# VectorE subtracts for a group of split tiles one group sooner (LAG 2 to 1)

**Profile.** One profiled execution on the slowest core, in us unless ns is written; L12 is line 12 of the kernel. 1 busy time (PEld: TensorE's weight loads), 2 busy tenths in 40 slices (PEclk: granted clock), 3 DMA queues, 4 the chain that ended last, 5 costly groups with the idle time before them and its releaser, 6 DMA issues.

```text
span 1602.3 us, 15424 instructions
## 1 busy us (share of the span) xinstructions
PE 1472.6 (92%) x4564; PEld 841.5 (53%) x4564; DVE 1430.1 (89%) x1096; ACT 487.8 (30%) x515; POOL 1013.9 (63%) x642
## 2 busy tenths in 40 slices
PE   0168999999999999999999999999999999999999
PEld 0034555565555555565555655555555655556555
DVE  0157999989999899999999899998999899998995
ACT  0012333333333333233333323333333332323232
POOL 7778888888888778686868868686786830000000
PEclk9979999999999999999999999999999999999999
DMA  3576878967777767676786777767766666785520
GB/s 96 111 174 158 191 173 193 219 157 171 171 170 165 186 169 167 164 169 154 173 188 171 165 169 161 179 163 174 178 162 171 154 169 160 177 201 133 118 59 0
DMA packets 113401, 255.68 MB, mean 160 GB/s; under 512 B 23862, under 2 KB 54303, under 8 KB 113346
## 3 DMA queue, kind: packets, MB, share of 16 engines
q1 hardware_dynamic: 92912, 249.68, 63.1%
q0 software_dynamic: 20416, 5.43, 4.0%
q10 hardware_dynamic: 18, 0.01, 0.0%
HBM read 236.40 MB, written 18.62 MB: 159 GB/s over the span
## 4 chain that ended last, share of the span: by engine, by line
PE 67%; DVE 18%; issue 8%; POOL 2%; DMA 2%; SPq 1%; ACT 0%; DVEq 0%; POOLq 0%; ACTq 0%
PE acc L759 39%; DVE prod L551 9%; PE acc L769 9%; PE acc L765 8%; PE acc L766 8%; DVE low L562 6%; POOL emb L370 2%; PE ps_m L793 2%; DMA shift_x<-x_dram 1%; DVE cur L608 1%; SPq L246 1%; PE ps_m L783 1%; PE ps_m L785 1%; DVE cur L613 1%; PE ps_m L800 0%
## 5 line engine op out<-in xcount | busy, mean ns | idle before, releaser
L370 POOL DMA_INDIRECT emb<-in_tbl,ids_now x624 | 1005.5, 1611 | 282.2 <-issue 187.1
L759 PE MATMUL acc<-prod,w_sb 128*128 128x512 f32 (+1 forms) x2048 | 939.5, 596 | 30.3 <-DVE prod L545 15.5
L551 DVE TENSOR_TENSOR prod<-tile_x,tile_h 128x1280 f32<-128x1280 f32 x512 | 737.3, 1483 | 59.5 <-PE acc L769 34.4
L485 ACT ACTIVATE high<-prod 128x1024 fp32r<-128x1024 f32 (+2 forms) x320 | 365.8, 1143 | 963.7 <-PE acc L769 679.7
L759 PEld LDWEIGHTS acc<-prod,w_sb 128*128 128x128 f32 (+1 forms) x2048 | 387.8, 191 | 399.5 <-issue 358.7
L562 DVE TENSOR_TENSOR low<-prod,high 128x1024 fp32r<-128x1024 f32 (+2 forms) x320 | 423.3, 1323 | 1.5 <-ACT high L485 1.5
L765 PE MATMUL acc<-high,w_high 128*128 128x512 f32 (+1 forms) x704 | 407.1, 578 | 0.0
L545 DVE TENSOR_TENSOR prod<-shift_x 117x2048 f32<-117x2048 f32 (+1 forms) x128 | 258.1, 2017 | 90.5 <-DMA shift_x<-x_dram 63.3
L766 PE MATMUL acc<-high,w_low 128*128 128x512 f32 (+1 forms) x704 | 277.5, 394 | 0.0
L769 PE MATMUL acc<-low,w_high 128*128 128x512 f32 (+1 forms) x704 | 223.5, 406 | 43.5 <-DVE low L562 42.8
L765 PEld LDWEIGHTS acc<-high,w_high 128*128 128x128 f32 (+1 forms) x704 | 133.5, 190 | 94.6 <-issue 73.1
(11 more groups left out here) (49 smaller groups left out, 188.7 us busy)
## 6 DMA issues: line engine op xcount, KB each, us to landing
tile_x<-x_dram SPq DMA_DIRECT2D x160, 512.0 KB, 8.5
shift_x<-x_dram SPq DMA_DIRECT2D x465, 156.0 KB
tile_h<-h_dram SPq DMA_DIRECT2D x128, 512.0 KB, 11.0
emb<-in_tbl,ids_now POOLq DMA_INDIRECT x624, 2.3
h_dram<-next_h SPq DMA_DIRECT2D x32, 256.0 KB, 5.6
x_dram<-emb_t SPq DMA_DIRECT2D x30, 256.0 KB, 2.5
shift_x<-x_dram SPq DMA_DIRECT2D x30, 78.0 KB
x_dram<-emb_t SPq DMA_DIRECT2D x32, 56.0 KB, 2.2
```

What stands on the lines that cost most here:

```text
L370: nc.gpsimd.indirect_dma_start(out=emb[:, p, f * DIM:(f + 1) * DIM], out_offset=None, in_=tables[f], in_offset=bass.IndirectOffsetOnAxis(a ...
L485: nc.scalar.activation(high[0:rows, part, 0:slab.split, :], prod[0:rows, slot, tiles, :], ACT.Copy).then_inc(high_made, 1)
L551: last = nc.vector.tensor_tensor(prod[:, slot, :, piece:piece + PIECE], tiles[:, :, cols], h[:, u:u + 1, cols].broadcast_to([PART, XT, PIE ...
L759: last = nc.tensor.matmul(acc, w, prod[0:rows, slot, c, :], start=slab.first and c == 0, stop=slab.last and not slab.split and c == many - 1)
```

**Old kernel.**

| | before |
|---|---|
| time, median of 3 (lowest to highest) | 1608.24 us (1606.85 to 1610.12) |
| profiled execution, its time | 1604.09 us |
| profiled execution, its span | 1602.3 us |
| PE busy | 1472.6 us, 92% |
| DVE busy | 1430.1 us, 89% |
| ACT busy | 487.8 us, 30% |
| chain that ended last, largest shares | PE 67%, DVE 18%, issue 8% |

**Computes.**

```python
e = jnp.stack([tbl_0[ids[:, 0]], ..., tbl_38[ids[:, 38]]], axis=1)      # 2048 x 39 x 16
z0 = einsum('bid,bjd->bdij', e, e).reshape(B, D, 39 * 39)
cur0 = relu(einsum('bdk,kl->bld', z0, W0))                               # 128 channels
next_h, direct0 = split(cur0, 2, axis=1)
z1 = einsum('bid,bjd->bdij', e, next_h).reshape(B, D, 39 * 64)
cur1 = relu(einsum('bdk,kl->bld', z1, W1))                               # 128 channels
z = sum(concatenate([direct0, cur1], axis=1), axis=-1)
h = relu(concatenate([z, dense_ctx], axis=1) @ W_top1 + b_top1)
h = relu(h @ W_top2 + b_top2)
y = h @ W_top3
```

**Patch.** Behind the products of slab i, DVE now subtracts for slab i - 1 and no longer for slab i - 2. Products, matmuls, buffers and transfers stay as they are, and so does ACT's order.

```diff
-SLOTS, HIGHS, LAG = 4, 2, 2
+SLOTS, HIGHS, LAG = 4, 2, 1
```

**Forecast.** The prediction took PE to bound the steady part, with DVE close behind. From 1608.2 us it took 24 us of steady waits for low and 3 us at the ends: about 1581 us, range 1570 to 1597 us.

**Outcome.** Change in run time: +3.2%.

| | before | after |
|---|---|---|
| time, median (lowest to highest) | 1609.18 us (1606.85 to 1610.82) | 1674.24 us (1647.51 to 1678.00) |
| profiled execution, its time | 1604.09 us | 1676.83 us |
| PE idle ahead of a matmul with low | 42.8 us | 5.6 us |
| PE idle ahead of the loop's transposes, for gathers | not listed | 110.0 us |
| POOL busy | 1013.9 us | 1260.6 us |

The kernel became slower: ratio 1.032, 95% interval 1.027 to 1.038. The four executions of after lie apart (1676.83, 1647.51, 1678.00 and 1671.64 us); the ratio rests on the second and the last, because the comparison leaves out executions over 1.5% above the fastest.

The account below looks back on a forecast made before the run.

Parts of the forecast that it names:

- PE bounds the kernel, DVE close behind: In the kernel's steady part PE sets the time, with DVE close behind it.
- PE's steady waits for low: PE's waits ahead of matmuls with low, 250 to 1550 us: 23.9 us in 27 waits, expected to vanish, minus 24 us.
- some 3 us at the ends: Saving counted from PE's waits for low at the start and the end of the execution: 3 us.
- 3 of 19: Of some 19 us of PE's waits for low at start and end, 3 counted as saved; DVE itself waits for transfers.
- The change adds and removes no work: Each subtraction only moves ahead of one slab's products (2.89 us in layer 1); no work is added or removed.
- DVE has time to spare: DVE can stand behind ACT's rounding when far ahead: it already waits for PE before layer 0's products, 26.2 us in 13 waits.
- The strongest way to slower: Stalls on high take DVE's layer 0 lead; PE waits 1.5 us in each of 31 half blocks: about 1630 us; slower, chance 0.08.

**Why the prediction was wrong.**

The forecast was 1581 us, faster with chance 0.84; the kernel took 1674.24 us and was slower. The main cause is that gathers, POOL's indirect transfers of embedding rows for a later block, were held on POOL, ten of them for 26.7 to 76.8 us, so that PE stood in front of the transposes that need their rows: 110.0 us in the profile after. With the gathers of 13 of the 16 blocks left out the same kernel took 1559.22 us. With all gathers kept and one 0.28 us addition of 64 partitions on DVE replaced by one of 128 partitions, it took 1554.63 us, and PE no longer waited for gathers in the loop.

- **PE bounds the kernel, DVE close behind.** Right for the kernel before, and for the changed kernel without its gathers: PE was busy for 94% of that span.
- **PE's steady waits for low, what rounding leaves of a product and DVE computes, vanish, minus 24 us, and some 3 us at the ends.** The mechanism was right and the term was too small. Without gathers the change is worth 48.4 us (1607.57 against 1559.22). Of 42.8 us between the two profiles' spans 1603.3 and 1560.5, PE's idle time ahead of the matmuls with low gave 37 (43.7 to 6.3). That includes the waits in the first blocks, of which the forecast counted 3 of 19. The busy time of PE itself also fell by 13 us (1472.9 to 1459.7), while the weight loads of these matmuls waited 65 us less for low (77.4 to 12.0): a wait of a weight load that overlaps a matmul is not in PE's idle time. These figures overlap and are not to be added.
- **The change adds and removes no work, so the time is what PE, DVE and ACT gain and lose.** This is the step that failed. POOL's gathers stand in the sum at nothing, and no reason is given. In the kernel before they did cost nothing, although nine were held there for 12.0 to 23.9 us: with the gathers of 13 blocks left out, its time stayed the same (ratio 0.999). In the changed kernel the same gathers cost 110.0 us of PE's time in the profile, and 115 us between the medians with and without them (1674.24 - 1559.22).
- **DVE has time to spare, as it already waits for PE in the same places.** True of DVE, but these stops were also where gathers got in. Each block has one short addition of 64 partitions, and before, in the loop, a stop of DVE for PE followed it: 3.5 us in every other block, some 0.6 us in the others. The gathers begun during it took at most 2.7 us. In the first block no stop followed, and there the gather took 23.9 us. The change puts a subtraction, that for slab 10, between the products of slabs 11 and 12, where nothing stood. In the profile after, six blocks had no stop left while a gather was let in at the addition, and the next gather was held for 26.7 to 48.1 us; three had a stop of 2.9 us, and there it took 0.94 us. With a wait added on DVE that made such a stop in every other block, the same contrast came out: 0.94 to 0.95 us in the six blocks with the stop, 26.7 to 42.5 us in the six without. These compare blocks within a trace; no run adds the stop in every block.
- **The strongest way to slower: stalls behind ACT's rounding, 1630 us.** Not the cause. The profile after does show 125.1 us of DVE waiting for ACT, but without gathers 19.8 us are left.

The accounts agree. Between the profiled spans of before and after the kernel lost 72.7 us (1602.3 to 1675.0): 42.8 us saved by LAG 1, as between the two kernels without gathers, and 110.0 us of PE waiting for gathers make a loss of 67.2 us. The remaining 5.5 us are not assigned. Some of it can be the clock: in PE's longest wait, 275.65 to 330.45 us, it ran nothing and the granted clock was 0.53 of 2.4 GHz in the mean, near the lower level of 1.2 GHz. From 330.45 to 337 us it was 0.77, and from 337 to 360 us, with PE busy throughout, 1.00 again.

The Trainium skill, page "SBUF — State Buffer", section "Who interferes with whom", says that VectorE and GpSimd share one pair of SBUF ports, and that an instruction of VectorE with two SBUF inputs contends with one of GpSimd that reads SBUF. The trace agrees for the gathers, which read their row numbers from SBUF, in so far as held ones ended when DVE stopped (six of ten, 0.8 us after the stop began) or ran L608, an addition of 1.2 us with one input in PSUM (four, 0.9 us after it began). The Trainium skill, same page, section "SBUF: two separate sides", says that whoever starts first has the pair for the whole instruction while the other blocks. By that a gather would get in at the next end of a DVE instruction, as those of 1.1 us did here; but ten were blocked for 26.7 to 76.8 us, over many such ends, and the measurement decides. Why one gets in and another does not is open, beyond this: in the profile after, all six holds that did not follow straight on another one began behind a gather that was let in as the addition of 64 partitions began, and with 128 partitions in its place none began there.

**What to carry to other kernels.**

An engine's idle time can be a service to another: before you close the gaps of VectorE, look at what GpSimd does in them, and read the longest of its instructions, not only their mean. A gather here has a deadline, the transpose that needs its rows, and GpSimd's low busy share (63% before) said nothing of whether it would be met: single gathers were held for up to 76.8 us. If a promising change comes out slower, leave out the work of the newly waiting engine in both kernels: here this separated a gain of 48 us from a loss of 115 us in one pair of runs.

**What was not expected of the hardware.**

- In the profile after, a gather on POOL took 0.94 us while DVE stood, mostly 1.1 to 2.5 us beside a busy DVE, and up to 76.8 us when held; a held one ended 0.8 us after DVE stopped, or 0.9 us after it began its 1.2 us instruction that reads PSUM.
- With a 0.28 us addition of 128 columns on 64 partitions the kernel took 1674.24 us, with one on 128 partitions in its place 1554.63 us. That addition also had another second input and wrote another tile. The 128 partitions alone do not prevent a hold: added behind every fourth slab, such additions had one behind seven of 16 gathers that were let in as they began.
- Three reductions of 0.27 us with one SBUF input on DVE passed during one hold of 45.9 us and did not end it.
